# Square sums on 128 columns of weights, and masks put several times, in a delta-rule and local-attention kernel

### What is the reference?

```python
# delta rule: q and k are normalised by their length over each head's 64 channels
q = q / (jnp.linalg.norm(q, axis=-1, keepdims=True) + EPS)
k = k / (jnp.linalg.norm(k, axis=-1, keepdims=True) + EPS)
def step(s, inp):
    qt, kt, vt, at, bt = inp
    s = s * at[..., None]
    u = jnp.einsum('bhd,bhdv->bhv', kt, s)
    s = s + bt[..., None, None] * (kt[..., None] * (vt - u)[..., None, :])
    out = jnp.einsum('bhdv,bhd->bhv', s, qt)
    return (s, out)
...
# local attention: each window of 64 looks at itself and the window before
sim = jnp.einsum('bhwid,bhwjd->bhwij', bq, bk)
mask = (i < j) | (i > j + WINDOW) | (j == -1)
sim = jnp.where(mask, -jnp.finfo(sim.dtype).max, sim)
attn = jax.nn.softmax(sim, axis=-1)
```

### Which lines change?

The square sums take a whole block of 128 tokens as weights, and write all 128 output partitions in one matmul. So that q's rows still come out swapped, ScalarE writes q's squares with the two halves of each block exchanged. In local attention the mask of block 0 is put a second time after `turn_k(layer, 0)`, and the mask of block 1 is put four times in a row. Each put starts its bank afresh, so the contents are the same.

```diff
@@ prep_ssq
                     for c in range(1 - i, NC):
                         at = (i * NC + c) * 2
-                        for half in range(2):
-                            own = c * C + (half if i else 1 - half) * Q
-                            nc.tensor.matmul(pj[block_rows(half), at:at + 2], sqb[:, i, own:own + Q], sel[:, :], start=True, stop=True)
+                        nc.tensor.matmul(pj[:, at:at + 2], sqb[:, i, tile(c)], sel[:, :], start=True, stop=True)
...
                 for c in range(1, NC):
                     at = (2 * NC + c) * 2
-                    for half in range(2):
-                        own = c * C + half * Q
-                        mm = nc.tensor.matmul(pj[block_rows(half), at:at + 2], qk[:, own:own + Q], sel[:, :], start=True, stop=True)
+                    mm = nc.tensor.matmul(pj[:, at:at + 2], qk[:, tile(c)], sel[:, :], start=True, stop=True)
                 mm.then_inc(ssq_mm.sem, 1)
@@ read_q
-                nc.scalar.activation(sqb[:, 0, LEAD:], q_bank(b)[:, LEAD:], ACT.Square).then_inc(q_read.sem, 1)
+                nc.scalar.activation(view(sqb, LEAD + Q, [[C, NCF], [-Q, 2], [1, Q]]), q_bank(b)[:, LEAD:].rearrange("p (c q t) -> p c q t", q=2, t=Q),
+                                     ACT.Square).then_inc(q_read.sem, 1)
@@ put_mask
-                def put_mask(layer, c):
+                def put_mask(layer, c, times=1):
...
-                    for e in range(2):
+                    for e in (0, 1) * times:
                         nc.tensor.matmul(pb[:, S[c] + e, :], ones[:, :], view(flags, min(c, 1) * C, [[0, AP2], [1, C]]),
                                          start=True, stop=True)
@@ the order of a layer
                     put_mask(layer, 0)
                     turn_q(layer, 0)
                     turn_k(layer, 0)
+                    put_mask(layer, 0)
                     turn_q(layer, 1)
                     turn_k(layer, 1)
                     score(layer, 0)
-                    put_mask(layer, 1)
+                    put_mask(layer, 1, 4)
                     turn_q(layer, 2)
                     score(layer, 1)
```

### What did one profiled run look like?

One profiled execution on the slowest core, in us unless ns is written; L12 is line 12 of the kernel. 1 busy time (PEld: TensorE's weight loads), 2 busy tenths in 40 slices (PEclk: granted clock), 3 DMA queues, 4 the chain that ended last, 5 costly groups with the idle time before them and its releaser, 6 DMA issues. The chain is left out here.

```text
span 406.5 us, 15307 instructions; the slowest of 8 cores (399.7 to 406.5 us)
## 1 busy us (share of the span) xinstructions
PE 359.0 (88%) x6616; PEld 278.5 (69%) x6616; DVE 267.6 (66%) x575; ACT 164.1 (40%) x342; POOL 158.1 (39%) x229
## 2 busy tenths in 40 slices
PE   2767999989999999999999989989998698887985
PEld 1335877967968968868878867864874576646764
DVE  4345687788797787886985985645248663397633
ACT  3542425325334344335235212321234664545742
POOL 1415767497546466375384293300102100021020
PEclk9786899999999999999999999987899899999999
DMA  6886000000000000000000000000001010010100
GB/s 169 247 233 193 7 2 5 3 2 3 3 3 3 5 3 4 3 2 3 3 3 4 4 3 3 2 4 0 2 0 26 2 28 2 1 28 0 29 2 19
DMA packets 8726, 10.76 MB, mean 26 GB/s; under 512 B 1194, under 2 KB 6740, under 8 KB 8660
## 3 DMA queue, kind: packets, MB, share of 16 engines
q1 hardware_dynamic: 8660, 9.79, 8.9%
HBM read 8.53 MB, written 0.20 MB: 21 GB/s over the span
## 5 line engine op out<-in xcount | busy, mean ns | idle before, releaser
L471 PE MATMUL b_wk<-b_td,b_em 64*64 64x64 f32 x1280 | 46.9, 221 | 4.1 <-DVE b_em L1023 3.7
L852 ACT ACTIVATE b_ysb<-b_wk 128x512 f32<-128x512 f32 x40 | 23.9, 598 | 61.4 <-PE b_wk L471 61.4
L471 PEld LDWEIGHTS b_wk<-b_td,b_em 64*64 64x64 f32 x1280 | 41.7, 135 | 7.4 <-DVE b_em L1023 6.2
L1300 POOL TENSOR_TENSOR b_mt<-b_mt,b_em 128x192 f32<-128x192 f32 x48 | 39.5, 823 | 15.3 <-DVE b_em L1023 15.1
L454 PE MATMUL b_lv<-b_kq,b_kr 64*64 64x64 f32 x1536 | 37.8, 229 | 5.0 <-issue 4.4
L1314 POOL TENSOR_TENSOR b_kr<-b_kr,b_tot 128x256 f32<-128x256 f32 x40 | 26.4, 661 | 33.3 <-PE b_lv L454 33.3
L488 PE MATMUL b_wk<-b_ysb,b_tT 64*64 64x64 f32 x1024 | 39.1, 224 | 0.0
L454 PEld LDWEIGHTS b_lv<-b_kq,b_kr 64*64 64x64 f32 x1536 | 31.0, 138 | 10.8 <-issue 7.6
L2146 POOL TENSOR_TENSOR d_qx<-d_qx,d_qc 128x512 f32<-128x512 f32 x6 | 7.6, 1273 | 76.6 <-DVE d_qx L1991 76.6
L1023 DVE TENSOR_TENSOR b_em<-b_lv,w_masks 128x512 f32<-128x512 f32 x48 | 32.5, 677 | 5.4 <-PE b_lv L454 5.2
L488 PEld LDWEIGHTS b_wk<-b_ysb,b_tT 64*64 64x64 f32 x1024 | 34.7, 137 | 1.8 <-ACT b_ysb L852 0.8
(11 more groups left out here) (307 smaller groups left out, 837.7 us busy)
## 6 DMA issues: line engine op xcount, KB each, us to landing
w_wqkv<-in_wqkv_dram SPq DMA_DIRECT2D x2, 768.0 KB
d_vs<-d_vs SPq DMA_DIRECT2D x8, 130.0 KB, 2.4
w_ff<-in_ff_w_dram SPq DMA_DIRECT2D x3, 256.0 KB, 4.4
w_w<-in_w_dram SPq DMA_DIRECT2D x2, 341.0 KB
w_wv<-in_v_w_dram SPq DMA_DIRECT2D x1, 512.0 KB, 6.8
w_wo<-in_out_w_dram SPq DMA_DIRECT2D x1, 512.0 KB, 10.7
w_awo<-in_wo_dram SPq DMA_DIRECT2D x2, 256.0 KB
w_wqka<-in_k_w_dram SPq DMA_DIRECT2D x1, 448.0 KB, 6.6
```

The costliest lines, as they stand in the source:

```text
L471: mm = nc.tensor.matmul(wk[r, h, cols(c)], em[r, e_slot(l, h), cols(c)], td[b % 2][r, h, cols(c)], start=True, stop=True)
L852: nc.scalar.activation(ysb[:, :, :], wk[:, :, 0:TC], ACT.Copy).then_inc(y_copy.sem, 1)
L1300: nc.gpsimd.tensor_tensor(v, v, halves(em, (e_slot(l, 0) + 1) * TC + Q, n, True, TC - Q, [2 * TC, 2]), ALU.add).then_inc(mt_up.sem, 1)
```

### How fast was the old version?

| what | value |
|---|---|
| time, median of 3 runs | 409.06 us (409.05 to 409.26) |
| profiled execution, its time and its span | 408.24 us, 406.5 us (core 0, the slowest; the others 399.7 to 405.1) |
| TensorE busy, granted clock, 100 to 140 us | 38.87 of 40.00 us, 1.00 |
| VectorE busy, 100 to 140 us | 30.65 of 40.00 us |
| square sums of q and k (L530), of q k (L537) | 224 and 96 TensorE instructions, weights 128x64 |
| ScalarE's square of q (L869), a copy that swaps blocks (L863), both 128x384 | 492 ns, 491 ns |
| mask matmul (L1721), bf16, 512 columns | 12 instructions, 379 ns median |
| TensorE granted clock, 319.7 to 322.4 and 322.4 to 326 us | 1.00, 0.56 |

### What was predicted before the run?

The prediction took TensorE to set the pace in the delta-rule stage, so longer square sums are paid once per head pair: 409.1 + 6.6 - 0.5 (waits) - 0.7 (masks), about 414.5 us, range 412.0 to 416.2.

### Faster or slower?

New time over old: 1.0411, so slower.

The kernel after takes 425.87 us (median of 4 runs, 425.27 to 426.25), the kernel before 409.06: ratio 1.0411, 95% interval [1.0393, 1.0429], so 4.1% slower. The profiled execution took 426.25 us; its slowest core, core 0, has a span of 424.4 us.

What follows compares the result with a forecast made beforehand.

Steps and rivals of the forecast that it cites:

- the sum: Whole kernel: 409.1 + 6.6 for square sums - 0.5 for waits - 0.7 for masks, about 414.5 us.
- the forecast 6.6: Delta-rule stage: seven of eight head pairs' square sums lie inside the steps and together add 6.6 us.
- The price of a wide matmul instruction: Square sums: about 0.11 us for each of 20 matmuls, from six token sums with one moving column at 112 ns each.
- the width of the weights: Square sums: 20 matmuls with 128 weight columns take 2.2 us, 0.95 us more per head pair than 40 with 64.
- waits would absorb 0.5 us: Start of the delta-stage steps: waits there may absorb about 0.5 us of the longer square sums.
- one turn of q: Local attention: q's turn took 3.44 us against 2.05 in the second layer; gap-filling masks may return 1.4 us, counted as 0.7.
- The 408.0 us that the prediction named for cheap wide matmuls: Strongest opposing case: wide matmuls at 55 to 60 ns cost nothing extra, the clock's return gives 408.0 us; chance of faster 0.07.
- The swapped write of q's squares: ScalarE: the square in swapped blocks costs the same, 491 ns for a copy in that order against 492 for the square.

### Why was the prediction wrong?

**The main cause.** Wider weights made each head pair's square sums last 2.33 us in place of 1.26, and in these longer stretches of matmuls with only two moving columns, or shortly behind them, the granted clock of TensorE fell from 1.00 to 0.50. It did so at 46 of the 56 square sums from the second to the eighth on the eight cores, for 3.4 or 6.8 us each time; before, it was 1.00 there on all cores. On the slowest core, over the six steps between these square sums (a step is the work from one head pair's square sums to the next pair's), the square sums themselves cost 6.4 us more and the low clock 11.4 us: 17.85 us, and its span grew by 17.9 us.

Three runs show that the clock is the larger part. With the wide square sums and no added masks the kernel took 430.29 us (ratio to the kernel before 1.0531 [1.0488, 1.0574]). The same with 128 moving columns in place of two took 416.25 us (1.0203 [1.0169, 1.0237]): each stretch was 0.1 us longer (2.43 us), but the clock held at 1.00 in and behind the second to the eighth on all cores. That is 8.2 us above the kernel before (408.03 us in these runs), as much as seven square sums grew by (7 times 1.17 us). With the old 64-column matmuls put twice, also 2.43 us at full clock, the clock fell again and the kernel took 430.21 us (1.0516 [1.0453, 1.058]).

**The step that failed: the sum had no term for the clock.** The prediction priced a stretch of TensorE work by its own length at full clock, and took everything behind it as unchanged. It used the clock only as a gain, in local attention. Had the clock held, the sum would have come out: 409.06 us, 7.5 us for seven square sums (7 times 1.07), less 2.1 us that the masks gave when put alone, is about 414.5 us, and 414.5 had been forecast. That agreement is luck in part, as three smaller misses cancel: the square sums grew by 0.9 us more than the forecast 6.6, waits took up nothing of an expected 0.5 us, and the masks gave 1.4 us more than 0.7. The measured 425.87 us lie 11.4 us above that sum.

The trace of before held the warning, and the prediction priced the wide matmul on its very neighbour. Timeline of TensorE on core 2 of the kernel before, 24 matmul instructions with 128 columns of weights and one moving column at the end of the delta stage:

```profile
282.88 3.06 PE L1496 MATMUL d_pb<-w_columns,w_w 128*128 128x1 f32 x24 [0.45 <-PEq L298]
```

The windows of TensorE on the same core (columns: window, length, busy, granted clock, DMA share, GB/s):

```profile
283.00:284.00 1.00, 1.00 (x12) 1.00 0.00 0
284.00:285.00 1.00, 1.00 (x11) 0.84 0.00 0
285.00:286.00 1.00, 1.00 (x7) 0.50 0.00 0
286.00:288.00 2.00, 2.00 (x8) 0.50 0.00 0
288.00:290.00 2.00, 2.00 (x9) 0.50 0.00 0
```

TensorE is busy all the time, and the clock halves within two us. The price of a wide matmul instruction, 112 ns, was read from six that come right behind these in program order, on core 0. There the clock was still 1.00 in both rows and fell to 0.50 only at 288.7 us, 1.8 us behind the six; on core 1 it did not fall there at all. The clock over one row does not tell what follows from that row.

**What held: the width of the weights.** That 20 matmul instructions with 128 columns of weights take longer than 40 with 64 columns was forecast, at 0.95 us more a head pair, and 1.07 was measured: 117 ns each, where the instruction with one moving column from which the price was taken needed 112. The Trainium skill, "TensorE: Matmul & The Clock Gate", section "LDWEIGHTS (loading the stationary operand)", gives a weight load a time that goes with its columns alone, P / 1.2 ns; for 128 columns that is an estimate of 107 ns, and the trace lies a little above it, at 117. "TensorEngine Tiling (Array Packing)", section "Key Properties", of the Trainium skill says that different tiles can run LdWeights and Matmul in parallel; the trace agrees, with 31 ns an instruction of 64 columns when the two halves of the output alternate, under a third of the 117 ns.

**What fell: that waits would absorb 0.5 us.** The forecast took off 0.5 us for waits at the start of the steps. Steps in which the clock held grew by 1.06 us, from 29.10 to 30.16 us, so all of the square sums' growth came through.

**The masks: right in kind, too small.** The added mask matmuls were to return 0.7 us, by filling TensorE's gaps in local attention. Put alone they gave 2.1 us (405.94 us against 408.03, ratio 0.9948 [0.9932, 0.9964]). The forecast took one turn of q that ran at the low clock on core 0, 1.4 us, and halved it because other cores had not dropped there. But in the trace of before two others had: local attention took 98.6 us on core 0, 98.4 on core 1 and 100.1 on core 7, where the clock fell in both layers, against 97.0 on the other five, and the kernel's time is that of its slowest core. With the masks all eight cores of the profiled execution took 97.0 us. (The 408.0 us that the prediction named for cheap wide matmuls does not follow from its own 0.7 us either: 409.1 - 0.7 is 408.4.)

**The swapped write of q's squares: right.** It was forecast to cost nothing, and it took ScalarE 490 ns, where the plain square took 492. In the run with 128 moving columns it was in place too, and the steps grew by 1.16 to 1.17 us, all of it the 1.17 us by which the square sums grew (2.43 against 1.26).

**Left open.** Stretches between 1.26 us (behind which the clock held on all cores before) and 2.33 us were not tried, nor numbers of moving columns between 2 and 128. A step lost 1.4 us where the clock was low for 3.4 us, the fall beginning behind the square sums, and 2.9 us where it was low for 6.8 us, the fall beginning inside them. It is not settled why, at one length of stretch, the fall came at one place or the other, or not at all (10 of 56).

### What carries over to other kernels?

Price a stretch of TensorE work with few moving columns twice: by its length, and by what the granted clock does during and behind it; a TensorE that was busy by the profile lost half its clock here. Two 64-column halves that run side by side can beat one 128-column matmul when almost nothing streams (here 1.26 against 2.33 us a head pair), and where the weights must be loaded anyway, streaming 128 columns in place of two cost 0.1 us a stretch here, kept the clock at 1.00 and made the kernel 14.0 us faster. Before trusting a price from a row, look at the granted clock of the next few us on all cores.

### What did the runs show of the hardware that was not expected?

- The granted clock fell to 0.50 with TensorE busy for 1.00 of every us, during or behind 20 matmul instructions with 128 columns of weights (2.33 us at full clock) and 80 with 64 columns (2.43 us), with two moving columns in each.
- It held during and behind 20 matmul instructions with 128 columns of weights and 128 moving columns in 2.43 us.
- A low clock lasted 3.4 or 6.8 us and cost a step 1.4 or 2.9 us, with nothing in between: in the last four steps the lengths 31.6 and 33.0 us recur on all cores, beside 30.16 us without a fall.
- Sixty-four times the moving columns cost 5 ns more a matmul instruction with 128 columns of weights (122 against 117 ns).
